# GpSimd multiplies and adds up the equal-key table of the preparation, in place of VectorE

### What does this kernel compute?

```python
edge_index = jnp.stack([src, dst])
x = _layernorm(x + _L0_gnn_ref(x, edge_index, edge_weight, L0_gnn_W, L0_gnn_b), axis=-1)
x = _layernorm(x + _L1_gnn_ref(x, edge_index, edge_type_8, ...), axis=-1)
x = _layernorm(x + _L2_gnn_ref(x, edge_index, ...), axis=-1)
x = _layernorm(x + _L3_gnn_ref(x, edge_index, edge_attr_64, ...), axis=-1)
# in each of them, with other messages:
out = jax.ops.segment_sum(msgs, dst_f, num_segments=N)
```

### What does the change do?

The table of equal keys is still made on VectorE. Its product with the triangle and the sum over its rows go to GpSimd, the sum as halvings (14 to 7, to 4 with the middle column kept, to 2, to 1) into a new tile `twins`, which has two halves by parity, as `win` now has. GpSimd does this for item k-1 ahead of its picks for item k. VectorE waits for it (`twinned`) before it overwrites the table, and in `rank_hot`, where the mask by `win` now stands.

```diff
@@ -562,7 +562,8 @@
             w2 = sb(ctx, "prep_w2", [P, 2, 3, GC, 2], BF16)
             fld = sb(ctx, "prep_fld", [P, 2, 2, GC])
             key2 = sb(ctx, "prep_key2", [P, GC, 2], BF16)
-            win = sb(ctx, "prep_win", [P, GC], I32)
+            win = sb(ctx, "prep_win", [P, 2, GC], I32)
+            twins = sb(ctx, "prep_twins", [P, 2, GC])
             twin = sb(ctx, "prep_twin", [P, GC, GC])
             lower = sb(ctx, "prep_lower", [P, GC, GC])
             within = sb(ctx, "prep_within", [P, 2, GC])
@@ -602,12 +603,14 @@
                 "prep", "zeroed posted hotd hot_key scaled wdone prefix_ready prefix_free hot_rank place_ready place_free")
             product, done, chain, final, turned, dsq, rooted, tidy, scaled_rows, filled, copied, cleared, over_ready = sems(
                 "prep", "product done chain final turned dsq rooted tidy scaled_rows filled copied cleared over_ready")
+            alike, twinned, tchain = sems("prep", "alike twinned tchain")
             totalled, slots_out, begun, taken = sems("prep", "totalled slots_out begun taken")
             fields_blank, ends_out, cleaned = sems("prep", "fields_blank ends_out cleaned")
             attr_in = sems("prep", "attr_in0 attr_in1")
             terms_out = sems("prep", "terms_out0 terms_out1")
             term_ready, term_taken, terms_done, spares, si_ready = sems("prep", "term_ready term_taken terms_done spares si_ready")
-            KEY_STEPS, RANK_STEPS, ADD_STEPS = 6, 8, 2
+            KEY_STEPS, RANK_STEPS, ADD_STEPS = 2, 9, 2
+            TWIN_STEPS = 4
             STEPS = KEY_STEPS + RANK_STEPS + ADD_STEPS
             with nc.Block() as block:
                 @block.sync
@@ -670,9 +673,22 @@
                     nc.gpsimd.memset(OJF[:], 0.0).then_inc(fields_blank, 1)
                     pool.wait_ge(zeroed, 1)
                     n = pool.value_load(turns_to[0:1, NCH:NCH + 1], min_val=1, max_val=KCAP // SL)
+
+                    def earlier_twins(k, s, own):
+                        par, G_ = s % 2, nc.gpsimd
+                        pool.wait_ge(alike, k + 2)
+                        own.step(G_.tensor_tensor(out=twin[:], in0=twin[:], in1=lower[:], op=ALU.mult))
+                        own.step(G_.tensor_tensor(out=twin[:, :, 0:7], in0=twin[:, :, 0:7], in1=twin[:, :, 7:14], op=ALU.add))
+                        own.step(G_.tensor_tensor(out=twin[:, :, 0:3], in0=twin[:, :, 0:3], in1=twin[:, :, 4:7], op=ALU.add))
+                        own.step(G_.tensor_tensor(out=twin[:, :, 0:2], in0=twin[:, :, 0:2], in1=twin[:, :, 2:4], op=ALU.add))
+                        G_.tensor_tensor(out=twins[:, par], in0=twin[:, :, 0], in1=twin[:, :, 1], op=ALU.add).then_inc(twinned, 1)
+
                     with pool.Fori(0, n) as i:
+                        own = Chain(pool, tchain)
+                        own.base = i * (SL * TWIN_STEPS)
                         for s in range(SL):
                             k, par = i * SL + s, s % 2
+                            earlier_twins(k - 1, (s - 1) % SL, own)
                             pool.wait_ge(item_ready[s], i * 16 + 16)
                             passed(pool, tick)
                             g = pool.value_load(itm[0:1, s, 2:3], min_val=0, max_val=NG - 1)
@@ -695,6 +711,9 @@
                             nc.gpsimd.tensor_copy(wm[:, par, 0:3], fg[:, 2:5, :]).then_inc(posted, 1)
                             pool.wait_ge(posted, k + 1)
                             passed(pool, tick)
+                    own = Chain(pool, tchain)
+                    own.base = n * (SL * TWIN_STEPS)
+                    earlier_twins(n * SL - 1, SL - 1, own)
                     pool.wait_ge(terms_done, 1)
                     pool.iota(spare_rows, [[P, NG * GC]], base=NSLOT, channel_multiplier=1,
                               allow_small_or_imprecise_dtypes=True).then_inc(spares, 1)
@@ -748,6 +767,10 @@
                     own.step(V.memset(cnt[:], 0.0))
                     own.step(V.memset(RK[:], 0.0))
                     own.step(V.memset(within[:], 0.0))
+                    own.step(V.memset(twin[:], 0.0))
+                    own.step(V.memset(twins[:], 0.0))
+                    own.step(V.memset(win[:], 0))
+                    dve.sem_inc(alike, 1)
                     own.step(V.memset(wm[:], 1.0))
                     own.step(V.tensor_copy(iob[:], iota_row[:]))
                     own.step(V.tensor_tensor(out=lower[:], in0=over(iota_row[:, 0:GC], GC), in1=rows(iota_row[:, 0:GC], GC),
@@ -779,19 +802,17 @@
                         n0 = own.n
                         dve.wait_ge(posted, k + 1)
                         dve.wait_ge(hot_key, k + 2)
-                        own.step(V.tensor_single_scalar(win[:], off[:, par], 7, op=ALU.arith_shift_right))
-                        own.step(V.scalar_tensor_tensor(out=key2[:], in0=over(win[:], 2), scalar=MISS, in1=over(kk[:, par], 2),
+                        own.step(V.tensor_single_scalar(win[:, par], off[:, par], 7, op=ALU.arith_shift_right))
+                        own.step(V.scalar_tensor_tensor(out=key2[:], in0=over(win[:, par], 2), scalar=MISS, in1=over(kk[:, par], 2),
                                                         op0=ALU.mult, op1=ALU.add))
                         dve.wait_ge(scaled, k + 1)
                         dve.wait_ge(wdone, k + 1)
                         V.tensor_tensor(out=halves(OJ[:, par]), in0=pairs(key2[:], BK), in1=same_rows(iob[:, 0:BK], BK),
                                         op=ALU.is_equal).then_inc(hot_key, 1)
-                        own.step(V.tensor_tensor(out=twin[:], in0=over(key2[:, :, 0], GC), in1=rows(key2[:, :, 0], GC),
-                                                 op=ALU.is_equal))
-                        own.step(V.tensor_tensor(out=twin[:], in0=twin[:], in1=lower[:], op=ALU.mult))
-                        own.step(V.tensor_reduce(within[:, par], twin[:], AX, ALU.add))
-                        own.step(V.scalar_tensor_tensor(out=within[:, par], in0=win[:], scalar=0.0, in1=within[:, par],
-                                                        op0=ALU.is_equal, op1=ALU.mult))
+                        dve.wait_ge(twinned, k + 1)
+                        V.tensor_tensor(out=twin[:], in0=over(key2[:, :, 0], GC), in1=rows(key2[:, :, 0], GC),
+                                        op=ALU.is_equal).then_inc(alike, 1)
+                        dve.wait_ge(alike, k + 2)
                         assert own.n - n0 == KEY_STEPS
 
                     def places(s):
@@ -814,6 +835,9 @@
                         own.step(V.tensor_tensor(out=prod[:, :, 0:48], in0=prod[:, :, 0:48], in1=prod[:, :, 50:BK], op=ALU.add))
                         own.step(V.tensor_tensor(out=prod[:, :, 0:24], in0=prod[:, :, 0:24], in1=prod[:, :, 26:50], op=ALU.add))
                         own.step(V.tensor_reduce(rank[:], prod[:, :, 0:26], AX, ALU.add))
+                        dve.wait_ge(twinned, k + 2)
+                        own.step(V.scalar_tensor_tensor(out=within[:, par], in0=win[:, par], scalar=0.0, in1=twins[:, par],
+                                                        op0=ALU.is_equal, op1=ALU.mult))
                         own.step(V.tensor_tensor(out=rank2[:], in0=over(rank[:], 2), in1=over(within[:, par], 2), op=ALU.add))
                         V.tensor_tensor(out=halves(OHr[:, par]), in0=pairs(rank2[:], P), in1=same_rows(iob[:], P),
                                         op=ALU.is_equal).then_inc(hot_rank, 1)
```

### What did one profiled run look like?

The page is one execution under the profiler, slowest core; times in us unless marked ns, Lnnn a source line. Parts: engine busy times, 40 slices in busy tenths (PEclk is TensorE's granted clock), DMA queues, the critical chain, the costliest instruction groups (busy, mean ns, idle before and its releaser), DMA issues. The chain is left out here.

```text
span 9596.0 us, 273508 instructions
## 1 busy us (share of the span) xinstructions
PE 8259.4 (86%) x104317; PEld 6652.9 (69%) x104317; DVE 7365.0 (77%) x11853; ACT 3337.2 (35%) x7029; POOL 2389.3 (25%) x3076
## 2 busy tenths in 40 slices
PE   5777774399987999999699999987886999689994
PEld 4554552299985666666466666665886999689994
DVE  7888888888876776667566666657997888778885
ACT  3777773100004444444244444422330000033331
POOL 2111110000013555555255555540331000100003
PEclk8999996599998999999899999997558999799997
DMA  3333332366663333333233333323872222167671
GB/s 96 112 110 109 110 111 73 81 245 253 244 237 125 119 121 119 116 121 111 72 114 122 119 121 116 118 85 110 305 291 85 97 91 94 53 227 251 245 252 45
DMA packets 391861, 1349.76 MB, mean 141 GB/s; under 512 B 109907, under 2 KB 173437, under 8 KB 353277
## 3 DMA queue, kind: packets, MB, share of 16 engines
q1 hardware_dynamic: 274397, 1061.32, 31.4%
q10 hardware_dynamic: 58592, 167.31, 4.6%
q0 software_dynamic: 58688, 118.70, 4.0%
HBM read 940.84 MB, written 406.28 MB: 140 GB/s over the span
## 5 line engine op out<-in xcount | busy, mean ns | idle before, releaser
L2080 PE MATMUL typed_GP<-typed_hd,typed_Gb 128*128 128x256 bf16 x15288 | 1942.9, 274 | 0.0
L2015 ACT CAST typed_Gb<-typed_GP 128x768 bf16<-128x768 f32 (+1 forms) x1568 | 1336.5, 852 | 1276.8 <-PE typed_GP L2061 641.3
L2080 PEld LDWEIGHTS typed_GP<-typed_hd,typed_Gb 128*128 128x128 bf16 x15288 | 1367.0, 98 | 555.5 <-issue 251.0
L1922 POOL DMA_INDIRECT es_d<-X x1568 | 1575.3, 1005 | 524.8 <-issue 477.0
L1967 DVE TENSOR_TENSOR typed_hd<-typed_recv,typed_iota2b 128x768 bf16<-128x768 bf16 (+1 forms) x1568 | 929.8, 593 | 641.3 <-PE typed_GP L2080 641.1
L1977 DVE CAST typed_Gb<-typed_GP 128x384 bf16<-128x384 f32 (+1 forms) x1568 | 924.9, 590 | 322.6 <-PE typed_GP L2065 166.6
L2061 PE MATMUL typed_GP<-typed_H,typed_hsT 128*32 128x384 bf16 x18816 | 1055.1, 330 | 68.3 <-ACT typed_H L2008 68.3
L723 ACT ACTIVATE prep_OJF<-prep_OJ,prep_fld 128x98 bf16<-128x98 bf16 x3136 | 861.9, 368 | 122.2 <-DVE prep_OJ L787 121.9
L2061 PEld LDWEIGHTS typed_GP<-typed_H,typed_hsT 128*32 128x32 bf16 x18816 | 357.7, 95 | 525.5 <-issue 239.9
L953 PE MATMUL prep_PS<-prep_OJF,prep_OHr 128*128 128x490 bf16 x1582 | 466.8, 462 | 233.7 <-DVE prep_OHr L818 233.7
L1809 PE MATMUL mpnn_GP<-mpnn_hd,mpnn_et 128*128 128x128 f32 x4802 | 578.7, 277 | 2.4 <-issue 1.4
(11 more groups left out here) (587 smaller groups left out, 13745.8 us busy)
## 6 DMA issues: line engine op xcount, KB each, us to landing
typed_rows<-slott_d SPq DMA_DIRECT2D x196, 832.0 KB, 4.4
HB<-slot_d SPq DMA_DIRECT2D x98, 1568.0 KB
es_d<-gcn_blank ACTq DMA_DIRECT2D x49, 3136.0 KB, 10.1
ba_rows<-slot_d SPq DMA_DIRECT2D x49, 3136.0 KB
mpnn_et<-es_d SPq DMA_DIRECT2D x147, 768.0 KB, 4.3
X<-et_d SPq DMA_DIRECT2D x98, 1024.0 KB
heads_rows<-slot_d SPq DMA_DIRECT2D x49, 1568.0 KB
et_d<-wt_early SPq DMA_DIRECT2D x112, 512.0 KB, 2.6
```

What stands on the lines that cost most here:

```text
L1922: pool.indirect_dma_start(es_d, bass.IndirectOffsetOnAxis(ap=SI[:, at:at + 1], axis=0), ET[:, i % 2, c, :], None).then_inc(scattered[i % 2 ...
L2015: act.copy(Gb[:, par, 0:2, 0:w], GP[:, 3 * par:3 * par + 2, 0:w]).then_inc(evA, 1)
L2080: mm = pe.matmul(agg(a), gathered(par, ch, k), hd[:, par, ch, :], start=q0 == 0 and ch == 0 and k == 0, stop=False, skip_group_check=True)
```

### What were the times without the change?

| what | value |
|---|---|
| median of 3 runs | 9602.92 us (9598.43 to 16421.09) |
| the profiled execution's own time | 9597.78 us |
| its span in the profile | 9596.0 us, mean granted TensorE clock 0.903 |
| busy over the span | PE 86%, DVE 77%, ACT 35%, POOL 25% |
| items, from the count of `twin` operations | 112, their first at 126.1 us and their last at 1519.5 us |
| busy from 120 to 1520 us | DVE 1211.53, PE 1079.25, ACT 1039.45, POOL 262.91 of 1400 us |

### Did it help?

Change in run time: -0.8%.

The changed kernel takes 9526.69 us (median; 9522.01 to 9527.21), the kernel before on the same chip 9601.85 us. The ratio is 0.992, with a 95% interval of 0.9904 to 0.9936: faster by 75 us, and by more than the measurement is uncertain. One run of the kernel before took 16421.09 us, far above the others; ratio and interval are of the fast runs alone. The profiled execution after has a span of 9524.6 us, 71.4 us less than before.

The account below looks back on a forecast made before the run. VectorE was taken to set the pace of the preparation: 9603 us, less 84 us for work leaving VectorE, plus 17 us for late starts behind GpSimd, gave 9536 us, with 8 in 10 between 9502 and 9610 us.

Parts of the forecast that it names:

- VectorE sets the item: Preparation: VectorE sets the pace, busy 1211 of 1400 us at 12.55 us an item, so what leaves it shortens the item.
- One reason given: Preparation: TensorE and ScalarE each sit idle over 2 us per item, waiting for a one-hot from VectorE.
- What leaves VectorE: Preparation: product, 367 ns, and row sum, 357 ns, leave VectorE, each with a gap of about 0.05 us: 0.8 us an item.
- The gaps: On VectorE, beside the product and the row sum: about 0.05 us each, counted as saved with them.
- Two more waits on semaphores: Waits added by the change, which should be met already: 0.05 us together, taken off the gain.
- What GpSimd takes back: VectorE's short bf16 operations can start late behind a GpSimd operation: 0.15 us an item, 17 us, off the gain.
- the picks: GpSimd, behind its five new operations: with stops from VectorE, picks end some 1 us before the next item needs them.
- The three microseconds for the five operations: GpSimd's five dependent operations, estimated at 0.7, 0.5, 0.4, 0.4 and 0.35 us, with waits between them about 3 us.
- The way to the other side: GpSimd held through nearly all VectorE bf16 operations: picks over a microsecond late, item grows by 0.4 us, to 9650 us.

### Why was the prediction right?

Predicted were 9536 us, within 9502 to 9610 us; measured 9527 us. The main cause of the outcome: the product with the triangle and the row sum (0.367 and 0.357 us an item, and two gaps of 0.034 us) left VectorE, which sets the pace of the preparation, 111 or 112 times. An item is the time from one table of equal keys to the next. What left is 0.79 us of it; one product of VectorE, now held up by GpSimd, takes 0.17 us more, and short steps take 0.04 us less, which leaves 0.66 us, just what the item lost. A kernel in which GpSimd did as many sums on a spare table and VectorE kept its own took 9620.9 us; against it the changed kernel is 94 us faster, of which some 7 us are not the work that left (an extra signal cost the other kernel 0.12 us an item, and its product was held 0.06 us less). With the product with the triangle alone moved the kernel took 9561.8 us, about half of the gain.

The prediction's sum was 0.8 us leaving, less 0.05 for waits, less 0.15 for holds, or 0.60 us an item; 0.66 us was measured. Step by step:

- That VectorE sets the item: right. An item went from 12.55 to 11.89 us, or by 0.66 us; VectorE's busy time in it went from 10.90 to 10.31 us and the rest from 1.65 to 1.59 us. In all six kernels, the four experiments included, the item moved nearly with VectorE's busy time, from 11.83 to 12.75 us; the one exception is the kernel with the record adds ahead of the rank, where busy time was 0.07 us lower than in the changed kernel and the item 0.04 us longer. TensorE's granted clock over the stretch rose from 0.91 to 0.93, but VectorE's operations and gaps account for the whole 0.66 us. One reason given does not hold: TensorE was idle for over 2 us an item waiting for a one-hot (2.05 us), but ScalarE only for 1.1 us; its longer wait, 2.3 us, was for TensorE.
- What leaves VectorE, 0.8 us an item: right, 0.79 us with its gaps. The gaps were put at 0.05 us each, where the rows have 0.035 us (3.9 us over 112); with 0.05 the sum is 0.82 us, and rounding it down to 0.8 made that good by luck.
- Two more waits on semaphores, 0.05 us: too much. VectorE's time without work fell by 0.067 us an item, which is the two gaps that went away; the waits added, met already, cost nothing that shows there. A separate signal placed in VectorE's chain, in the kernel that did the sums twice, did cost 0.12 us.
- What GpSimd takes back, 0.15 us: right in size, and in kind in so far as VectorE's steps start late behind a GpSimd operation. But it is not the short bf16 operations that do, as was written: it is one long one. The first product of the rank (1372 bf16 columns) went from 0.876 to 1.043 us, because it starts 0.09 us after a 98-column add of GpSimd. The other short operations gained 0.04 us, since the picks, now later, no longer meet them. The net is 0.13 us. Without the sums on GpSimd the product took 0.874 us again. The Trainium skill, in "SBUF — State Buffer", section "Who interferes with whom", says that a VectorE instruction with two SBUF inputs contends with a GpSimd instruction that reads SBUF, and that the one issued first decides who blocks. The product has two such inputs and is held by an add that started earlier, so the trace agrees with that much. The same page of the Trainium skill, in the section "SBUF: two separate sides", has the one that starts first keep the shared ports for its whole instruction. Here the hold ended 0.25 to 0.26 us into an add that the profile records at 0.40 us, so by the recorded times it was shorter; whether the record of the add outlasts its use of the ports, no run here shows.
- That the picks (GpSimd's eight short operations that fetch the next item's fields) would be ready 1 us before they are needed: too near. They were ready 3.7 us before. The three microseconds for the five operations held (2.8 us on average, some 0.75 of them for stops). But the prediction took the picks to be stopped many times more; in the item at 715 us only the first of the three subtractions, 1.06 us instead of 0.33, was held for long, beside the one-hot of the rank.
- The way to the other side, picks a microsecond late and 9650 us: it did not come about. GpSimd is busy for 5.0 us of an item of 11.9 us, and waits 5.7 us on average for the next table; the picks were never closer than 3.2 us behind the first item.

What the hold of the product cost is not simply there to be won back. With the GpSimd sums left out the product fell by 0.17 us, but the picks then fell on the mask (the step that keeps the counts of edges in the window), which rose from 0.174 to 0.283 us, and the kernel took 9518.5 us, 8 us less. With the record adds put ahead of the rank the product also fell to 0.87 us, the mask rose to 0.27 us, VectorE's idle time grew by 0.11 us an item in several small gaps, and the kernel took 9528.1 us.

### What carries over to other kernels?

When one engine sets the pace and another has idle time, move whole dependent steps with their gaps, and reckon the gain as the durations that leave, less the holds at the places where operations of the two engines newly meet. Look at what is under way on the helper at the start of each operation on the pacing engine: in this kernel an add that had started a tenth of a microsecond earlier cost 0.17 us, and five operations that were over in time cost the product nothing. A hold that is taken away at one place can come back at the next, so read all durations of the pacing engine again, not only the one that was aimed at.

### What did the runs show of the hardware?

- A VectorE product of 1372 bf16 columns takes 0.874 us alone. Started 0.09 us after a 98-column fp32 add of GpSimd it took 1.045 us, started 0.15 us after it 0.98 us: both fit a start of work 0.25 to 0.26 us after the add's start, in all 112 and 111 items.
- The other way round, GpSimd stands still beside that product: the 42-column add behind it took 0.80 us, and 0.29 us where the product did not overlap it.
- A mask on VectorE of only 14 columns, 0.174 us alone, took 0.28 us where GpSimd's copies ran beside it: a cast of 28 columns that had started 0.14 us earlier, and a copy of 84 columns that starts 0.01 us after it. Which of the two holds it was not tried. Where it met a 28-column subtraction instead, it took 0.20 us when that had started 0.11 us earlier and 0.26 us when 0.05 us earlier, which fits a start of work 0.13 to 0.14 us after the subtraction's start.
- In the kernel before, six products of 1372 columns took 0.91 to 0.93 us instead of 0.874. By the profile they start while a 14-column subtraction of GpSimd has 0.04 to 0.06 us left to run and 0.01 to 0.03 us before the next one, of 28 columns, which then took 1.04 to 1.05 us instead of 0.36: both engines lost time. Which of the two subtractions held the product, these rows do not tell.
